# A state-space block with a quantised linear layer on one core: output products in other slots, GpSimd's steps dealt anew, another end for the last block

## The chip, the core and the metric

The kernel runs on one core of one Trainium2 chip. The metric is device time in microseconds, the median of the runs shown. TensorE (PE) does the matrix products, VectorE (DVE), ScalarE (ACT) and GpSimd (POOL) do the element work, and SyncE's queue (SP) issues nearly all DMAs.

## What is computed

For 2 sequences of 4096 tokens with 256 channels, in float32 (cut to what matters):

```python
x = u
n = layernorm(x)                                   # over the 256 channels
xBCzA = n @ W_in.T                                 # x 256, B 32*64, C 32*64, z 256, A 32
xBC = causal_conv4(xBCzA[..., :CONV_DIM]) + conv_b # four taps along the tokens
dt = softplus(A);  A_cum = cumsum(-dt)             # per head, in chunks
Y_diag = einsum(C, B, exp(segsum(-dt)), X)         # inside a chunk
Y_off  = einsum(C, states carried over chunks, exp(A_cum))
y = Y_diag + Y_off + D * X
x = x + (y * silu(z + z_bias)) @ W_out.T
x = x + quant4(layernorm(x)) @ quant4(weight).T + bias   # blocks of 32, power-of-two scales
```

## The kernel before

The tokens are cut into 16 blocks of 512. A block has 16 pairs of heads. Each engine has its own program, written out by hand; engines meet by semaphores alone, and nothing sorts the work again. A `Steps` object counts one semaphore through named steps, and `after(name, b)` is the value to wait for.

In a block, each engine goes through 18 slots: `FRONT` names what a slot projects, the pairs 0 to 9, "X" (the x channels of the next block), 10 to 12, "Z" (the gate of the next block), 13 to 15. A slot `v` has two halves. In the first, TensorE projects the pair's B channels into the bank pair psB; ScalarE takes taps 3 and 2 of the conv from it (`conv_last`, `conv_next`), VectorE taps 0 and 1 (`conv_first`), and GpSimd adds the two partial sums (`add_taps`, line 830, into BB). In the second, the same runs for the C channels in psC (into CC). psB and psC are single, so the next slot's projection waits until VectorE has read the last. Behind the projections a slot works on the pair of the slot before (`tokens`, `scores`, `states`, `decays`) and writes the outputs of the pair before that (`outputs`). Slot 11 and slot 15 follow "X" and "Z" and have no pair behind them.

Into these slots the rest is laid by `if v == ...`. For the block before (`b - 1`) that is the end part, in two halves of 256 tokens: SP loads y back (`load_c`), GpSimd makes four steps on it (`c_step`: "yo", "yd", "yx", "gate"), TensorE multiplies by W_out (`c_project`, line 1531), VectorE adds the residual (`c_res`) and takes the statistics, GpSimd the root (`c_root`), ScalarE normalises (`c_norm`), VectorE and GpSimd quantise in turn (`c_exponents`, `q_scale`, `q_clip`, `c_binade`, `round_up`, `round_down`, `q_times`), TensorE transposes and multiplies (`c_transpose`, `c_linear`), and VectorE adds (`c_out`, line 629). The second half of it runs into the block after next. For the next block it is `u_transpose`, `a_...` and `r_...` (step sizes and their sums, stored by `store_sums`), `h_weighted`, `l_root` and `l_norm` (the layernorm for two blocks ahead). Most of these share one bank, psG, so their order on TensorE is fixed by hand as well.

After the last block no slots are left: the second half of block 14 and all of block 15's end part run by themselves, step by step, behind `run_blocks`.

Of the kernel before, what the change touches and what calls it, by code (L numbers as in the profile page):

```python
# [5 lines left out]
ALU = mybir.AluOpType  # L6
# [4 lines left out]
P = 128  # L11
# [56 lines left out]
def build(nc, u, w_in, conv_w, conv_b, z_bias, d_skip, w_out, f_w, f_b, f_dw, f_da, constf, constb, out):  # L68
# [8 lines left out]
    with ExitStack() as ctx:  # L77
# [3 lines left out]
        def sem(name):  # L81
# [60 lines left out]
        XQT = sb("XQT", [P, 2 * KT, P], BF16)  # L142
        POW = sb("POW", [P, NSUB])
# [30 lines left out]
        psG = ps[3][:, 1, :]  # L174
        psN3 = psN.rearrange("n (a c) -> n a c", c=CS)
        psW = [ps[2][:, 0, :], ps[2][:, 1, :], psT]
        psGb = psG.bitcast(BF16)[:, 0:512]

# [30 lines left out]
        r_pool = Steps(sem("r_pool"), "tail p1 r1 p2 r2 p3 dm", lead=1)  # L209
# [14 lines left out]
        c_dve = Steps(sem("c_dve"), "res0 stats0 aggr0 res1 stats1 aggr1 amax0 expo0 step0 inv0 fac0 "  # L224
                                    "bits0 clamp0 up0 q0 amax1 expo1 step1 inv1 fac1 "
                                    "out0 bits1 clamp1 up1 q1 out1", lead=1)
        q_pool = Steps(sem("q_pool"), "xs0 clip0 xq0 xs1 clip1 xq1", lead=1)
        c_act = Steps(sem("c_act"), "xqt0 xqt1", lead=1)
        n_act = Steps(sem("n_act"), "norm0 norm1", lead=1)
        c_pe = Steps(sem("c_pe"), "wot0 wot1 xqt0 ffn0 xqt1 ffn1", lead=1)  # L230
        c_pool = Steps(sem("c_pool"), "yo0 yd0 yx0 gate0 yo1 yd1 yx1 gate1 var0 rstd0 shift0 var1 rstd1 shift1", lead=1)
# [3 lines left out]
        N_RC = 8  # L235

# [37 lines left out]
        def _(sync):  # L274
# [75 lines left out]
            def load_c(b):  # L350
# [7 lines left out]
                for half in range(2):  # L358
                    cols = slice(half * HT, (half + 1) * HT)
                    for ct in range(2):  # L360
                        pairs = yo_d[b].rearrange("j (s r) t -> s j r t", s=NSUB)[:, ct * (NP // 2):(ct + 1) * (NP // 2)]
                        for s in range(2):
                            sync.dma_start(YO[half][:, ct, s * P:(s + 1) * P],
                                           pairs[half * 2 + s, :, 0:16, :]).then_inc(ld_y, 16)
                    sync.dma_start(YD[half], yd_d[b].rearrange("(c p) t -> p c t", p=P)[:, :, cols]).then_inc(ld_y, 16)
                sync.wait_ge(c_dve.sem, c_dve.after("res1", b - 1))
                sync.dma_start(UC, u_v[b]).then_inc(ld_uc, 16)

            def store_c(b, half):
                sync.wait_ge(c_dve.sem, c_dve.after(f"out{half}", b))  # L370
                sync.dma_start(out_v[b][half], XR[half].rearrange("p (s d) -> p s d", s=2)).then_inc(st_out[half].sem, 16)

            def body(b, p, a=True, c=True, tail=True, ln=True):
                g0 = b * NP
                for v in range(SLOTS):
# [7 lines left out]
                    if v == 6 and a:  # L383
                        store_sums(b + 1)
# [10 lines left out]
                    if v == 1 and c:  # L395
                        load_c(b - 1)

# [1409 lines left out]
```

## Time and profile before

| what | value |
| --- | --- |
| median of 3 runs | 1868.48 us (1864.9 to 1870.42) |
| profiled execution: its time | 1866.58 us |
| profiled execution: its span | 1864.8 us |
| busy: TensorE, VectorE, ScalarE, GpSimd | 1654.1, 1383.8, 1335.8, 1210.9 us |
| share of the span | 89%, 74%, 72%, 65% |
| mean granted clock of TensorE | 0.971 |

The span runs from the first to the last instruction. The loop over blocks begins at about 65 us and ends at about 1800; what stands before it loads and prepares weights. A busy TensorE includes the filling of its pipeline.

### The profile page before, as it was taken

What the parts mean: (1) busy time and instruction counts of PE and PEld (TensorE: products, weight loads), DVE (VectorE), ACT (ScalarE), POOL (GpSimd) and SP (SyncE); (2) the same over time, 40 slices, a digit from 0 to 9 for tenths busy, and PEclk for the clock granted to TensorE, in tenths of its full rate; (3) what the DMA queues carried; (4) which work ended last, traced back from release to release, by engine and by line L of the source; (5) the groups of instructions that cost most, each with busy time, mean ns of one, the idle gap of its engine ahead of it and who ended that gap; (6) DMA issues with size and microseconds to landing.
All of it is one profiled execution on the core that took longest, in us unless ns stands there. A gap on an engine that the chain in (4) does not pass through costs nothing.

```text
span 1864.8 us, 83282 instructions
## 1 busy us (share of the span) xinstructions
PE 1654.1 (89%) x36194; PEld 1348.9 (72%) x36194; DVE 1383.8 (74%) x2623; ACT 1335.8 (72%) x2398; POOL 1210.9 (65%) x1208
## 2 busy tenths in 40 slices
PE   3888999999899999989999998999999999999963
PEld 2676877777777777777778777777877777787741
DVE  4676878787787878778787877878787777878652
ACT  5866787776778777677877777777777777777640
POOL 2454676757667675867767586776758677675743
PEclk8898999999999999999999999999999999999985
DMA  6010202121020212202021210202121020212111
GB/s 159 22 25 13 82 19 82 29 70 40 22 80 25 82 29 55 56 23 82 23 82 28 64 47 22 82 23 83 28 74 39 21 82 23 71 28 72 27 36 47
DMA packets 174052, 92.98 MB, mean 50 GB/s; under 512 B 78585, under 2 KB 169466, under 8 KB 173690
## 3 DMA queue, kind: packets, MB, share of 16 engines
q1 hardware_dynamic: 172420, 87.28, 16.8%
q8 instruction: 288, 4.72, 1.1%
q14 instruction: 74, 0.61, 0.1%
q10 hardware_dynamic: 1270, 0.38, 0.1%
HBM read 51.43 MB, written 36.18 MB: 47 GB/s over the span
## 4 chain that ended last, share of the span: by engine, by line
PE 43%; DVE 20%; ACT 17%; POOL 10%; issue 6%; SPq 2%; DMA 2%; ACTq 0%; POOLq 0%; DVEq 0%
PE ps L1411 23%; DVE TAP L517 5%; PE ps L1466 5%; ACT TAP L1108 5%; PE ps L1394 4%; PE ps L1443 3%; DVE CC L514 3%; PE ps L1454 3%; ACT BB L1100 3%; PE ps L1481 3%; POOL BB L830 2%; POOL CC L830 2%; DVE BB L514 2%; ACT CC L1100 2%; DVE MM L539 2%
## 5 line engine op out<-in xcount | busy, mean ns | idle before, releaser
L1411 PE MATMUL ps<-UT,WALL 128*128 128x260 f16 x6912 | 871.5, 276 | 52.1 <-DVE TAP L517 50.3
L1411 PEld LDWEIGHTS ps<-UT,WALL 128*128 128x128 f16 x6912 | 651.3, 98 | 178.7 <-DVE TAP L517 62.6
L830 POOL TENSOR_TENSOR BB<-BB,TAP 128x512 f32<-128x512 f32 x256 | 326.8, 1277 | 330.4 <-DVE TAP L517 326.5
L830 POOL TENSOR_TENSOR CC<-CC,TAP 128x512 f32<-128x512 f32 x256 | 326.2, 1274 | 141.1 <-DVE TAP L517 139.5
L517 DVE SCALAR_TENSOR_TENSOR TAP<-ps,PAR,TAP 128x512 f32<-128x512 f32 x544 | 403.8, 742 | 0.0
L1100 ACT ACTIVATE BB<-ps,PAR 128x512 f32<-128x512 f32 x256 | 199.5, 779 | 249.1 <-PE ps L1411 247.3
L1108 ACT ACTIVATE TAP<-ps,PAR 128x512 f32<-128x512 f32 x544 | 372.7, 685 | 2.8 <-POOL CC L830 2.8
L514 DVE SCALAR_TENSOR_TENSOR CC<-ps,PAR,CC 128x512 f32<-128x512 f32 x256 | 191.9, 750 | 183.9 <-ACT TAP L1108 182.9
L514 DVE SCALAR_TENSOR_TENSOR BB<-ps,PAR,BB 128x512 f32<-128x512 f32 x256 | 191.8, 749 | 152.2 <-ACT TAP L1108 148.0
L1100 ACT ACTIVATE CC<-ps,PAR 128x512 f32<-128x512 f32 x256 | 200.5, 783 | 95.3 <-PE ps L1411 94.2
L1466 PEld LDWEIGHTS ps<-CC,BB 64*64 64x64 f32 x8192 | 145.4, 134 | 96.1 <-issue 96.0
L1466 PE MATMUL ps<-CC,BB 64*64 64x64 f32 x8192 | 178.3, 224 | 39.1 <-POOL CC L830 38.3
L539 DVE TENSOR_TENSOR MM<-ps,LM 128x512 f32<-128x512 f32 x256 | 174.6, 682 | 16.0 <-ACT YSB L1124 15.5
L1118 ACT ACTIVATE LM<-ps 128x512 f32<-128x512 f32 x256 | 155.1, 606 | 33.9 <-PE ps L1454 32.8
L1394 PE MATMUL ps<-CF,BB 128*128 128x128 f32 x1024 | 159.3, 279 | 4.6 <-POOL BB L830 3.9
L1113 ACT ACTIVATE BTK<-ps 128x512 f32<-128x512 f32 x256 | 153.2, 598 | 1.2 <-PE ps L1394 1.2
L1394 PEld LDWEIGHTS ps<-CF,BB 128*128 128x128 f32 x1024 | 117.2, 142 | 20.0 <-POOL BB L830 8.9
L1443 PE MATMUL ps<-XW,BTK 128*32 128x32 f32 x8192 | 117.8, 199 | 0.5 <-ACT BTK L1113 0.5
L525 DVE TENSOR_TENSOR_SCAN SCR<-D,ps 128x144 f32<-128x144 f32 x256 | 113.9, 445 | 4.4 <-PE ps L1443 4.3
L1454 PE MATMUL ps<-RM,RS 73*64 73x128 bf16 x2048 | 106.4, 226 | 7.4 <-DMA RM<-cs_d 7.3
L1481 PE MATMUL ps<-CC,SCR 128*16 128x64 f32 x4096 | 111.5, 227 | 0.0
L1486 PE MATMUL ps<-MM,XD 128*32 128x64 f32 x4096 | 105.3, 221 | 0.0
(155 smaller groups left out, 2144.7 us busy)
## 6 DMA issues: line engine op xcount, KB each, us to landing
yo_d<-YSB SPq DMA_DIRECT2D x256, 64.0 KB
LNU<-in_L_attn_u SPq DMA_DIRECT2D x16, 512.0 KB, 4.9
yd_d<-YSB SPq DMA_DIRECT2D x256, 32.0 KB
EU<-ecs_d SPq DMA_DIRECT2D x32, 256.0 KB
YDO<-yo_d SPq DMA_DIRECT2D x128, 64.0 KB
YDO<-yd_d SPq DMA_DIRECT2D x32, 256.0 KB
EU<-in_L_attn_u SPq DMA_DIRECT2D x16, 512.0 KB
out<-XRB SPq DMA_DIRECT2D x32, 256.0 KB, 2.2
```

The costliest lines, as they stand in the source:

```text
L514: v_.scalar_tensor_tensor(halves(dst), tap(src, 0), par[:, 0:1], halves(dst), ALU.mult, ALU.add).then_inc(f_dve.sem, 1)
L517: v_.scalar_tensor_tensor(t, tap(src, 1), par[:, 1:2], t, ALU.mult, ALU.add).then_inc(f_dve.sem, 1)
L539: v_.tensor_tensor(halves(MM[:, :]), psS, halves(LM[:, :]), ALU.mult).then_inc(m_dve.sem, 1)
L830: g_.tensor_tensor(dst, dst, TAP[tile][:, :], ALU.add).then_inc(f_pool.sem, 1)
L1100: a_.activation(halves(dst), tap(src, 3), ACT.Identity, bias=par[:, 4:5], scale=par[:, 3:4]).then_inc(f_act.sem, 1)
L1108: a_.activation(halves(TAP[tile][:, :]), tap(src, 2), ACT.Copy, scale=par[:, 2:3]).then_inc(f_act.sem, 1)
L1394: return nc.tensor.transpose(dst, src, (ident if idt is None else idt))
L1411: i = mm(dst, w[:, k, wp, :], utp[:, k, up, cols], start=n == 0, stop=n == KT * len(PARTS) - 1, skip_group_check=quadrant)
L1443: i = mm(psN3[jn * 32:(jn + 1) * 32, :, 1 + 2 * sub:3 + 2 * sub], BTK[:, sub, jn * 32:(jn + 1) * 32], XW[:, sub, base:base + 32].rearrange ...
L1454: i = mm(out_t[half * Q:(half + 1) * Q, sub], RS[e][:, c8, :], RM[e][:, c8, :].rearrange("r (h l) -> r h l", h=2), start=True, stop=True)
L1466: i = mm(psS[half * Q:(half + 1) * Q, h, sub * Q:(sub + 1) * Q], BB[e][h * NS:(h + 1) * NS, t:t + Q], CC[g % 3][h * NS:(h + 1) * NS, t:t + ...
L1481: mm(psY[sub * 32:sub * 32 + 16, Q + half * Q:2 * Q + half * Q], SCR[:, j, :, 2 * sub + half], CC[g % 3][:, t:t + Q], start=True, stop=True)
```

## The change

TensorE: `c_project` of half 0 goes from slot 9 to slot 11, of half 1 from slot 11 to slot 15. VectorE's `c_res`, statistics, `c_exponents` and `c_out` of the halves follow, so that half 0 is done with in slots 11 to 17 and half 1 in 15 to 3 of the block after; `c_out(b - 1, 0)` goes into the first half of slot 17. GpSimd's steps are dealt anew over the slots, `h_weighted`, `l_root`, `r_first`, `r_rest`, the root and the scaling of half 1 among them. ScalarE's `a_weights` goes to the first half of slot 6, its wait ahead of "X" is for "yx1" in place of "gate1". On SP `store_sums` goes from slot 6 to slot 14, and `load_c` is dealt over slots 1, 2 and 3. For the last block the first channel half of y is loaded in slot 16 (`load_last(0)`), the gating and the whole quantiser run on VectorE (`e_gate`, `e_quantised`, lines 689 and 700 of the new text), the two halves use two banks (`psE`) and two tiles (`QXE`), and the last `outputs` stand ahead of the last transposes of block 14.

```diff
+        QXE = [QX[:, :], MM[:, :]]
+        psE = [psG, psT]
+        def bank(b, i):
+            return i if b == NBLK - 1 else 0
...
+                load_c_half(b, 0)
...
+            def load_last(ct):
+                b = NBLK - 1
+                for e in range(2):
+                    sync.wait_ge(st_y[e].sem, st_y[e].done((b * (NP // 2) + (NP // 2 if ct else 7 - e)) * YST_DMAS))
+                if ct == 0:
+                    sync.wait_ge(c_pe.sem, c_pe.after("wot1", b - 1))
+                    sync.wait_ge(a_pool.sem, a_pool.after("gz", b))
+                    for k in range(2):
+                        heads = ecs_d[b][k * (NH // 2):(k + 1) * (NH // 2)].unsqueeze(1)
+                        sync.dma_start(ECS[:, k, :], heads.broadcast_to([NH // 2, HD, T])).then_inc(ld_y, 16)
                 for half in range(2):
                     cols = slice(half * HT, (half + 1) * HT)
+                    for s in range(2):
+                        sync.dma_start(YO[half][:, ct, s * P:(s + 1) * P], ...
+                    sync.dma_start(YD[half][:, ct, :], yd_d[b][ct * P:(ct + 1) * P, cols]).then_inc(ld_y, 16)
+                if ct == 0:
+                    load_uc(b)
...
-                    if v == 6 and a:
+                    if v == 14 and a:
                         store_sums(b + 1)
...
+                    if v == 2 and c:
+                        load_c_half(b - 1, 1)
+                    if v == 3 and c:
+                        load_uc(b - 1)
+                    if v == 16 and not a:
+                        load_last(0)
...
+            def e_gate(b, p, i):
+                cols = slice(i * HT, (i + 1) * HT)
+                dve.wait_ge(ld_y, y_loaded(b))
+                e_then(v_.tensor_tensor(YO[i], YO[i], ECS[:, :, cols], ALU.mult), f"yo{i}")
+                e_then(v_.tensor_tensor(YO[i], YO[i], YD[i], ALU.add), f"yd{i}")
+                dve.wait_ge(h_pool.sem, h_pool.after("xs", b))
+                e_then(v_.tensor_tensor(YO[i], YO[i], XC[p][:, :, cols], ALU.add), f"yx{i}")
+                dve.wait_ge(a_pool.sem, a_pool.after("gz", b))
+                v_.tensor_tensor(YO[i], YO[i], GZ[p][:, :, cols], ALU.mult).then_inc(e_dve.sem, 1)
...
-                    if v == 17 and c:
-                        c_out(b - 1, 0)
-                    if v == 16 and c:
+                    if v == 17 and c:
                         c_exponents(b - 1, 1)
...
-                    if v == 5 and a:
-                        r_rest(b + 1)
+                    if v == 13 and a:
+                        r_rest(b + 1)
...
+                    if v == 9 and ln:
+                        l_root(b + 2)
                     if v == 9 and a:
                         r_chunks(b + 1)
...
                             if c:
-                                act.wait_ge(c_pool.sem, c_pool.after("gate1", b - 1))
+                                act.wait_ge(c_pool.sem, c_pool.after("yx1", b - 1))
...
-                    if v == 9 and c:
+                    if v == 11 and c:
...
                         c_project(b - 1, 0)
...
+            outputs(last, NP - 1, NG - 1)
             pe.wait_ge(c_dve.sem, c_dve.after("out0", last - 1))
             c_transpose(last - 1, 1)
-            outputs(last, NP - 1, NG - 1)
             c_linear(last - 1, 1)
```

TensorE in slot 15 of a block before: projections (L1411, twelve products each), outputs of pair 12 (L1481 and L1486), then slot 16's projection, tokens and the transposes of half 0 (IDB).

```order
L1411 MATMUL ps<-UT,WALL 128x260 x24
L1481 MATMUL ps<-CC,SCR 16x64 x8
L1486 MATMUL ps<-MM,XD 32x64 x8
L1411 MATMUL ps<-UT,WALL 128x260 x12
L1394 MATMUL ps<-CF,BB 128x128 x4
L1394 MATMUL ps<-IDB,XQ 128x128 x4
```

The same place now (L1490 is the projection, L1613 the output product).

```order
L1490 MATMUL ps<-UT,WALL 128x260 x12
L1613 MATMUL ps<-WOT,YDO 128x256 x4
L1490 MATMUL ps<-UT,WALL 128x260 x12
L1560 MATMUL ps<-CC,SCR 16x64 x8
L1565 MATMUL ps<-MM,XD 32x64 x8
L1490 MATMUL ps<-UT,WALL 128x260 x12
L1473 MATMUL ps<-CF,BB 128x128 x4
L1473 MATMUL ps<-IDB,XQ 128x128 x4
```

The product of half 1 stands between slot 15's two projections, with no pair's work in that slot.

GpSimd in slot 9 before: the sum into BB, the four operations of `l_root` (NBA, VEA, RSTDA), the step "gate" of half 1 (GZ), the sum into CC, then `r_chunks` (DM) and the sums of slot 10.

```order
L830 TENSOR_TENSOR BB<-BB,TAP 128x512
L834 TENSOR_SCALAR NBA<-MVA 128x4
L835 TENSOR_SCALAR VEA<-MVA 128x4
L837 TENSOR_TENSOR RSTDA<-VEA,POW 128x4
L839 TENSOR_TENSOR NBA<-NBA,RSTDA 128x4
L924 TENSOR_TENSOR YDO<-YDO,GZ 128x512
L830 TENSOR_TENSOR CC<-CC,TAP 128x512
L905 TENSOR_TENSOR DM<-AB,MK 128x128
```

The same place now, from the step "gate" of half 1 on.

```order
L1006 TENSOR_TENSOR YDO<-YDO,GZ 128x512
L912 TENSOR_TENSOR CC<-CC,TAP 128x512
L916 TENSOR_SCALAR NBA<-MVA 128x4
L917 TENSOR_SCALAR VEA<-MVA 128x4
L919 TENSOR_TENSOR RSTDA<-VEA,POW 128x4
L921 TENSOR_TENSOR NBA<-NBA,RSTDA 128x4
L987 TENSOR_TENSOR DM<-AB,MK 128x128
```

`l_root` has gone behind the step "gate" and behind the sum into CC.

VectorE behind the last slot before: rounding and output sum of block 14, then the residual and the statistics of block 15 (the gating isn't here).

```order
L612 SCALAR_TENSOR_TENSOR QX<-QM,QX 128x512
L615 SCALAR_TENSOR_TENSOR QX<-QM,QX 128x512
L629 TENSOR_TENSOR XRB<-ps,XRB 128x512
L575 TENSOR_TENSOR XRB<-ps,EU 128x512
L581 BN_STATS STC<-XRB 128x6 x2
```

The same place now.

```order
L669 SCALAR_TENSOR_TENSOR QX<-QM,QX 128x512
L683 TENSOR_TENSOR XRB<-ps,XRB 128x512
L693 TENSOR_TENSOR YDO<-YDO,EU 128x512
L694 TENSOR_TENSOR YDO<-YDO 128x512
L696 TENSOR_TENSOR YDO<-YDO,XC 128x512
L698 TENSOR_TENSOR YDO<-YDO,GZ 128x512
L693 TENSOR_TENSOR YDO<-YDO,EU 128x512
L694 TENSOR_TENSOR YDO<-YDO 128x512
L696 TENSOR_TENSOR YDO<-YDO,XC 128x512
L698 TENSOR_TENSOR YDO<-YDO,GZ 128x512
L627 TENSOR_TENSOR XRB<-ps,EU 128x512
L634 BN_STATS STC<-XRB 128x6 x2
```

The eight gating steps stand on VectorE, both halves ahead of the first residual.

## Rows read from the trace of the kernel before

**Rows 1.** Stretches: slots 0, 1, 8, 9, 10-12, 15 of block 9, the end.

```profile
core 0: us, PE busy (x) PEld busy (x) DVE busy (x) ACT busy (x) POOL busy (x), PEclk, DMA share, GB/s
1044.51:1051.52 7.01, 5.87 (x137) 4.70 (x137) 5.45 (x10) 4.36 (x8) 5.40 (x5) 1.00 0.07 18
1051.52:1057.10 5.58, 5.58 (x141) 4.77 (x137) 4.39 (x9) 4.43 (x10) 2.39 (x2) 1.00 0.24 71
1094.57:1099.70 5.13, 5.13 (x134) 4.32 (x131) 3.65 (x8) 3.54 (x6) 3.12 (x3) 1.00 0.08 21
1099.70:1106.58 6.88, 6.88 (x148) 5.79 (x141) 4.46 (x12) 4.08 (x8) 6.49 (x8) 1.00 0.08 21
1106.58:1122.49 15.91, 15.29 (x305) 12.60 (x299) 13.03 (x26) 12.90 (x24) 11.81 (x11) 1.00 0.14 39
1134.25:1139.31 5.06, 3.42 (x63) 2.75 (x57) 4.25 (x7) 3.91 (x8) 1.03 (x2) 1.00 0.10 25
1810.00:1864.80 54.80, 19.10 (x66) 10.73 (x66) 12.62 (x31) 3.79 (x8) 18.16 (x22) 0.56 0.19 60
```

**Rows 2.** Waits of the whole run: us in total, times, longest.

```profile
PE ps L1466 <- POOL CC L830: 38.3, 47, 1.8
...
PE ps L1394 <- DVE XRB L629: 14.8, 13, 1.1
...
PE ps L1394 <- ACT WDT L1176: 8.9, 13, 0.7
...
PE ps L1454 <- DMA RM<-cs_d: 7.3, 9, 1.9
```

**Rows 3.** Timeline of TensorE: `scores` in slot 13, and at the end.

```profile
1126.83 0.69 PE L1466 MATMUL ps<-CC,BB 64*64 64x64 f32 x32 [0.59 <-POOL CC L830]
...
1800.25 0.85 PE L1466 MATMUL ps<-CC,BB 64*64 64x64 f32 x32 [1.61 <-POOL CC L830]
```

**Rows 4.** Timeline of GpSimd in slot 9: start, us, engine, line.

```profile
1105.53 0.24 POOL L834 TENSOR_SCALAR NBA<-MVA 128x4 f32<-128x4 f32 x1
...
1107.43 1.27 POOL L924 TENSOR_TENSOR YDO<-YDO,GZ 128x512 f32<-128x512 f32 x1
1108.65 1.27 POOL L830 TENSOR_TENSOR CC<-CC,TAP 128x512 f32<-128x512 f32 x1
```

**Rows 5.** Timeline of ScalarE in slot 10: `l_norm`.

```profile
1110.46 1.09 ACT L1129 ACTIVATE LNU<-LNU,NBA,RSTDA 128x256 f32<-128x256 f32 x2
```

**Rows 6.** Timeline of all engines from the last slot to the end.

```profile
1803.79 0.69 DVE L539 TENSOR_TENSOR MM<-ps,LM 128x512 f32<-128x512 f32 x1 [1.58 <-ACT YSB L1124]
...
1808.52 0.63 PE L1481 MATMUL ps<-CC,SCR 128*16 128x64 f32 x16
...
1812.42 1.22 SPq L357 DMA_DIRECT2D EU<-ecs_d  x2
...
1819.17 0.46 SPq L365 DMA_DIRECT2D YDO<-yd_d  x1
...
1823.74 1.26 POOL L913 TENSOR_TENSOR YDO<-YDO,EU 128x512 f32<-128x512 f32 x1 [15.89 <-DMA YDO<-yd_d]
...
1829.30 3.75 PE L1531 MATMUL ps<-WOT,YDO 128*128 128x256 f32 x8 [15.23 <-POOL YDO L924]
...
1838.51 0.69 DVE L575 TENSOR_TENSOR XRB<-ps,EU 128x512 f32<-128x512 f32 x1 [3.56 <-PE ps L1531]
...
1840.19 0.65 DVE L594 TENSOR_REDUCE QE<-QX 128x16 f32<-128x512 f32 x1
...
1841.50 0.23 DVE L620 TENSOR_SCALAR QE<-QE,FS 128x16 f32<-128x16 f32 x1
...
1844.15 0.43 DVE L609 TENSOR_SCALAR QM<-QM 128x512 f32<-128x512 f32 x1
1844.61 0.69 DVE L612 SCALAR_TENSOR_TENSOR QX<-QM,QX 128x512 f32<-128x512 f32 x1
...
1856.57 0.58 PE L1394 MATMUL ps<-IDB,XQ 128*128 128x128 bf16 x4 [4.25 <-POOL XQ L943]
...
1861.45 0.69 DVE L629 TENSOR_TENSOR XRB<-ps,XRB 128x512 f32<-128x512 f32 x1 [6.16 <-PE ps L1548]
```

## What I predicted

> **What bounds the kernel now.** I read the stretches first, then the waits by engine, then single slots in the order of time, then the end. Slot 8 of block 9, a slot with no extras, lasts 5.13 us and TensorE is busy for 5.13 of it, while VectorE, ScalarE and GpSimd are busy for 3.65, 3.54 and 3.12 [rows 1]: in the loop TensorE is the bound, and what can be won there is its waits and nothing else. The reader should see in rows 1 that other slots are not like that: slot 0 has 5.87 busy of 7.01, slot 15 only 3.42 of 5.06, while slot 9 is full at 6.88 because it carries an output product. Rows 2 name what TensorE waits for in the whole run. The end is a different thing: from 1810 on TensorE works 19.1 of 54.8 us [rows 1], and there a single chain of dependent steps sets the time [rows 6].
>
> I make the sum against the profiled execution, 1866.6 us (span 1864.8), which lies 1.9 under the median of the runs, 1868.5. A block is 18 slots, and there are 16 blocks.
>
> **Terms that go.**
> Slot 0: the token transposes of the next block wait for the sum `c_out(b - 1, 0)` on VectorE (line 629), 13 times, 14.8 us [rows 2]. Slot 0 and slot 1 issue the same TensorE work, and slot 0 takes 7.01 against 5.58 [rows 1], so a wait of 1.14 costs 1.43. The change moves that sum ahead of the second half's conv work in slot 17, and takes `c_exponents(b - 1, 1)` from slot 16 to behind it. The sum then ends before slot 0 begins. 13 x 1.43 = 18.6.
> Slot 6: the transposes wait for `a_weights` on ScalarE, 13 times, 8.9 us [rows 2]. It moves to the first half of the slot, ahead of four activations. 8.9.
> Slot 4: TensorE waits for the row DMAs, 9 times, 7.3 us [rows 2]; they stand in SP's queue behind the thirteen loads of `load_c` in slot 1. The loads are now dealt over slots 1, 2 and 3, so at most seven stand together. 7.3. The sums' stores (five DMAs) go from slot 6 to slot 14, where SP issues no row load; the rows that need them are asked for in slot 17. I cost that at nothing; without that cover it would put some 3 us into slot 1.
> Slots 5 and 10: `scores` waits for GpSimd's sum into CC, in all 38.3 us in 47 times [rows 2]. Ahead of that sum stand today `h_weighted`, `r_rest`, `q_times` and `l_root`; the first, second and last go behind it or to slot 13. What stays is slot 13's 0.59 [rows 3], whose `c_root(b - 1, 0)` isn't moved, in 15 blocks (8.9), and the last block's slots without a projection (three times 1.61, [rows 3], 4.8). 38.3 - 8.9 - 4.8 = 24.6.
> Slot 9: it is 6.88 against 5.13 for slot 8 [rows 1], the output product. That product goes to slot 11, the one of slot 11 to slot 15. 15 x 1.75 = 26.2.
> Sum 85.6. A refill after a wait, 0.29 beyond it in slot 0, isn't in the three terms taken from waits; at half of it, for the some 40 waits of slots 5, 6 and 10, 6.0 (an estimate).
>
> **Terms that come.**
> Slot 15 takes 1.75 of product into 1.64 of idle [rows 1]: 15 x 0.1 = 1.6. The product stands ahead of the second projection, so ScalarE gets that projection 1.75 later; ScalarE is busy 3.91 of the 5.06 there [rows 1], a slack of 1.15, and behind it stands the sigmoid of the gate, then slot 16's first activation. Bounds 0 and 1.75; I take 0.5, close to the 0.6 by which the slack falls short: 14 x 0.5 = 7.0.
> Slots 10 to 12, a new wait: `l_root` moves from ahead of the step "gate" of half 1 and the sum into CC to behind both. GpSimd's three rows say that these two take 1.22 and 1.23 start to start [rows 4], so `l_root` ends 2.45 later after the same start. Today it ends at 1105.53 + 1.90 = 1107.4 and `l_norm` begins on ScalarE at 1110.46 [rows 4, 5]: a reserve of 3.0. Slot 9 is also 1.75 shorter, so ScalarE arrives 1.75 sooner. 3.0 - 2.45 - 1.75 = -1.2: ScalarE stands still in slot 10, waiting for GpSimd. Queued behind it there are the slot's second pair of activations, the decay mask's Exp and the copy of outputs; VectorE's second conv half waits for them, and TensorE's second projection of slot 11 and first of slot 12 for that. In 10 to 12 TensorE is busy 15.29 of 15.91 [rows 1], so its reserve is 0.62. Bounds: 0, and the whole 1.75 if the wait for "gate" that ScalarE loses brings it there earlier still. I take 0.8 net for 13 blocks (1 to 13, those with both steps): 10.4.
> Sum 19.0. The loop: -85.6 - 6.0 + 19.0 = -72.6.
>
> **The end of the last block.** Today the last outputs start at 1808.52, behind the transposes of block 14's second half, though their operand MM was ready at 1803.79 + 0.69 = 1804.48 [rows 6]. The change puts the outputs first: 4.0 earlier. Then SP issues the loads from 1812.42, the last of both halves at 1819.17 [rows 6]; of these twelve steps and one more, six stay behind the last store, at 0.6 and 0.46 some 3.4 in place of the 7.2 to 1819.6. GpSimd starts at 1823.74; it would start 4.0 + 3.8 = 7.8 earlier, and the queue that holds half the bytes should land sooner than the 4.6 after the last issue; I take 9.2 (bounds 7.8 and 10.5, where the sum c_out of block 14 on VectorE, about 1813.5, ends last).
> From there the old chain runs 1823.74 to 1864.80, 41.1. The new one: four steps of the first half on VectorE, at 0.72 start to start (as 1844.61, [rows 6]), 2.9; two products one after the other at 3.75 each with the second half's steps hidden beside the first, 7.4; residual, stats and aggregates, 1838.51 to 1840.19, 1.7; then two quantiser passes on VectorE alone, each five small operations (1840.19 to 1841.73, 1.54), three of the kind of 1844.15 at 0.46 and four of 1844.61 at 0.72, 5.8, so 11.6; transposes to the output sum, 1856.57 to 1861.45, 4.9; the rest to the end, 3.35. Together 31.85, so 9.2 less. The first half's normalisation and linear layer are hidden beside the second quantiser pass. End: -18.4.
>
> At half clock a product takes 3.75 [rows 6], in the loop 1.75 [rows 1], and the granted clock of this stretch is 0.56 [rows 1]; TensorE stood idle 15.23 ahead of the first product [rows 6]. In the new order that idle is about 5 us (from the linear layer of block 14 to the first half's four steps). The Trainium skill (TensorE: Matmul & The Clock Gate, Part 1) says that the throttled state is the default and activity releases it. By the rule the products could run at the higher level.
>
> **The sum.** 1866.6 - 72.6 - 18.4 = 1775.6, so 1776.
>
> **Rivals.**
> (a) The ScalarE queue isn't held up, neither in slot 10 nor behind the sigmoid: for it speaks that idle of an engine that isn't the bound costs nothing; against it that all three other engines are in one ring with two banks. 1776 - 17.4 = 1759.
> (b) GpSimd becomes the bound of slots 5 to 9. It holds two sums and two steps a slot there, at 1.22 to 1.27 each [rows 4], 4.9 to 5.1 of a bare 5.13; slot 9 has 6.49 busy of 6.88 today [rows 1] and becomes 1.75 shorter. If each of the five slots is 0.5 longer in 14 blocks: +35, 1811. Against it: its steps have a slot or more until they are due.
> (c) The granted clock stays high at the end: two products at 1.75 and a linear layer at about half, -5.3, 1771.
> (d) TensorE's waits only move: the loop keeps its length, the end alone is won. 1866.6 - 18.4 = 1848. Against it: slot 15's idle is filled with work that TensorE must do anyhow.
> (e) Slower: the new wait on `l_root`. It decides if `l_root` ends 7.0 us later than I have it in each of 13 blocks (91 / 13), more than a whole bare slot of GpSimd backlog at slot 9. In slot 8 GpSimd is busy 3.12 of 5.13 today [rows 1], which speaks against it. Time from 1870 up, about 1880.
> (f) Neither the loop nor the end gains, since the moved work only waits elsewhere: 1866.
>
> **Chances.** Forecast 0.52, (a) 0.15, (b) 0.17, (c) 0.08, (d) 0.05, (e) 0.02, (f) 0.01. A difference under 0.3%, 5.6 us, couldn't be told from none. Faster: 0.52 + 0.15 + 0.17 + 0.08 + 0.05 = 0.97, same 0.01, slower 0.02. The range takes in (a) and (c) and reaches to the middle of (b): 1755 to 1808.
>
> **What would show it.** Slot 0 as long as slot 1; slot 9 as long as slot 8; slot 15 still about 5.1 but full; no wait on line 629's successor, on the weights' copy or on the rows. `l_norm` on ScalarE waiting for GpSimd's NBA, 1 to 2 us in each of 13 blocks, and slots 10 to 12 between 16 and 17. From the last load to the end about 32 us. Wrong I'd be if TensorE still waits for CC in slots 5 to 9 (then b), or if the last block's loads land later than VectorE is ready by more than 2 us.

## The result and the profile after

The changed kernel takes 1768.5 us (median of 4 runs, 1766.3 to 1770.7) against 1867.1 for the kernel before (4 runs on the same chip); the ratio is 0.9475, with a 95% interval of 0.945 to 0.950. The profiled execution took 1766.25, its span 1764.4. The prediction said 1776, so 7.5 us of the gain are missing in it.

The stretches of block 9, with the columns of [rows 1]: slots 0, 8, 9, 10 to 12, 15, and slots 16 and 17, which rows 1 lacks; last, the end from the last `scores` on.

```profile
998.36:1003.94 5.58, 5.58 (x142) 4.77 (x137) 5.41 (x14) 4.43 (x9) 2.48 (x3) 1.00 0.09 23
1044.67:1049.80 5.13, 5.13 (x134) 4.32 (x132) 3.65 (x8) 3.54 (x6) 3.12 (x3) 1.00 0.08 21
1049.80:1054.98 5.18, 5.18 (x140) 4.37 (x133) 4.48 (x12) 4.03 (x8) 5.02 (x5) 1.00 0.11 29
1054.98:1071.52 16.54, 15.41 (x304) 12.40 (x299) 11.76 (x23) 12.58 (x24) 13.57 (x15) 1.00 0.13 38
1083.29:1088.37 5.08, 5.08 (x71) 4.19 (x65) 4.33 (x8) 3.17 (x6) 1.03 (x2) 1.00 0.21 49
1088.37:1094.32 5.95, 5.13 (x112) 4.02 (x105) 4.24 (x9) 5.92 (x10) 5.65 (x5) 1.00 0.06 17
1094.32:1101.54 7.22, 7.22 (x146) 5.50 (x146) 5.00 (x9) 5.80 (x11) 6.83 (x9) 1.00 0.03 6
...
1719.29:1764.40 45.11, 22.06 (x206) 13.69 (x206) 26.10 (x56) 5.23 (x10) 5.43 (x11) 0.58 0.13 41
```

Slot 0 is as long as slot 1 was, slot 9 as long as slot 8, and slot 15 is no longer than before but TensorE now fills it (5.08 busy of 5.08, before 3.42 of 5.06). Slots 10 to 12 have grown from 15.91 to 16.54.

The waits of the whole run; the waits for `c_out` (line 629 before), the weights' copy and the rows [rows 2] have no successor among them.

```profile
PE ps L1490 <- DVE TAP L567: 30.9, 49, 3.8
...
ACT LNU L1204 <- POOL NBA L921: 24.2, 15, 1.8
...
PE ps L1545 <- POOL CC L912: 14.7, 31, 1.9
...
PE ps L1473 <- POOL XQ L1025: 8.9, 16, 2.3
...
PE ps L1522 <- ACT BTK L1188: 4.8, 15, 0.5
```

The wait for `CC` fell from 38.3 us in 47 times to 14.7 in 31. The second row is the new wait that the prediction worked out: `l_norm` on ScalarE waits for `l_root` on GpSimd. In the timeline of block 9's slots 10 and 11 it can be followed through four engines, in the order of the rows: GpSimd ends `l_root`, ScalarE's `l_norm` starts behind it, VectorE stands idle for 3.08 until ScalarE's tap for its second conv part is there, and TensorE's second projection of slot 11 waits for VectorE.

```profile
1059.86 0.20 POOL L921 TENSOR_TENSOR NBA<-NBA,RSTDA 128x4 f32<-128x4 f32 x1
...
1060.09 1.09 ACT L1204 ACTIVATE LNU<-LNU,NBA,RSTDA 128x256 f32<-128x256 f32 x2 [1.67 <-POOL NBA L921]
...
1062.46 0.75 DVE L564 SCALAR_TENSOR_TENSOR XC<-ps,PAR,XC 128x512 f32<-128x512 f32 x1 [3.08 <-ACT TAP L1183]
...
1063.92 1.50 PE L1490 MATMUL ps<-UT,WALL 128*128 128x260 f16 x12 [0.57 <-DVE TAP L567]
```

The end, in the timeline: the last `scores` (1719.29), the last outputs, the first gating step, now on VectorE, the products, the start of the first quantiser pass and the last sum.

```profile
1719.29 0.89 PE L1545 MATMUL ps<-CC,BB 64*64 64x64 f32 x32 [1.62 <-POOL CC L912]
...
1723.70 0.63 PE L1560 MATMUL ps<-CC,SCR 128*16 128x64 f32 x16 [1.39 <-DVE MM L589]
...
1732.96 0.69 DVE L693 TENSOR_TENSOR YDO<-YDO,EU 128x512 f32<-128x512 f32 x1 [0.30 <-DMA YDO<-yd_d]
...
1735.97 5.73 PE L1613 MATMUL ps<-WOT,YDO 128*128 128x256 f32 x16 [4.12 <-DVE YDO L698]
...
1744.51 0.69 DVE L648 TENSOR_REDUCE QE<-QX 128x16 f32<-128x512 f32 x1 [0.92 <-ACT QX L1220]
...
1761.13 0.69 DVE L683 TENSOR_TENSOR XRB<-ps,XRB 128x512 f32<-128x512 f32 x1 [4.36 <-PE ps L1633]
```

From the last `scores` to the gating were 1823.74 - 1800.25 = 23.5 us [rows 3, 6]; now 13.7. From the gating to the span's end were 41.1; now 1764.4 - 1733.0 = 31.4.

Slot by slot, from the first projection of a slot to that of the next in TensorE's timeline, mean of blocks 2 to 13, us:

| slots | 0 | 4 | 5 | 6 | 9 | 10-12 | 13-14 | 15 | 16 | 17 | all 18 |
|---|---|---|---|---|---|---|---|---|---|---|---|
| before | 7.01 | 5.89 | 6.76 | 6.49 | 6.88 | 15.94 | 11.77 | 5.05 | 5.46 | 7.98 | 108.6 |
| after | 5.58 | 5.43 | 5.35 | 5.76 | 5.20 | 16.53 | 11.77 | 5.08 | 5.94 | 7.22 | 103.3 |
| difference | -1.43 | -0.46 | -1.41 | -0.73 | -1.68 | +0.59 | 0.00 | +0.03 | +0.48 | -0.76 | -5.3 |

### The profile page after: what moved, and what is told of

It is laid out like the page before. It is cut to its first block, busy times and chain, and to the rows that moved or that the text cites. A ratio compares the mean times of both kernels' runs of the same rounds, so it can differ in the third digit from the quotient of the medians.

```text
span 1764.4 us, 83285 instructions
## 1 busy us (share of the span) xinstructions
PE 1640.6 (93%) x36194; PEld 1341.1 (76%) x36194; DVE 1371.8 (78%) x2637; ACT 1328.4 (75%) x2398; POOL 1194.4 (68%) x1194
## 3 DMA queue, kind: packets, MB, share of 16 engines
q1 hardware_dynamic: 172452, 87.28, 17.9%
## 4 chain that ended last, share of the span: by engine, by line
PE 58%; DVE 12%; ACT 12%; POOL 11%; issue 6%; DMA 1%; SPq 0%; ACTq 0%; POOLq 0%; DVEq 0%
PE ps L1490 29%; PE ps L1545 6%; PE ps L1473 5%; PE ps L1522 4%; DVE TAP L567 4%; ACT TAP L1183 3%; PE ps L1533 3%; POOL BB L912 3%; PE ps L1560 3%; PE ps L1633 2%; POOL CC L912 2%; PE ps L1565 2%; ACT BB L1175 2%; PE ps L1613 2%; DVE BB L564 1%
## 5 line engine op out<-in xcount | busy, mean ns | idle before, releaser
L1490 PE MATMUL ps<-UT,WALL 128*128 128x260 f16 x6912 | 867.3, 275 | 34.5 <-DVE TAP L567 30.9
L1490 PEld LDWEIGHTS ps<-UT,WALL 128*128 128x128 f16 x6912 | 647.5, 98 | 159.4 <-DVE TAP L567 46.8
L1545 PE MATMUL ps<-CC,BB 64*64 64x64 f32 x8192 | 178.7, 224 | 14.8 <-POOL CC L912 14.7
L1522 PEld LDWEIGHTS ps<-XW,BTK 128*32 128x32 f32 x8192 | 89.5, 112 | 22.7 <-issue 6.4
```

Source lines behind the costliest of these rows:

```text
L1490: i = mm(dst, w[:, k, wp, :], utp[:, k, up, cols], start=n == 0, stop=n == KT * len(PARTS) - 1, skip_group_check=quadrant)
L1522: i = mm(psN3[jn * 32:(jn + 1) * 32, :, 1 + 2 * sub:3 + 2 * sub], BTK[:, sub, jn * 32:(jn + 1) * 32], XW[:, sub, base:base + 32].rearrange ...
L1545: i = mm(psS[half * Q:(half + 1) * Q, h, sub * Q:(sub + 1) * Q], BB[e][h * NS:(h + 1) * NS, t:t + Q], CC[g % 3][h * NS:(h + 1) * NS, t:t + ...
```

## Experiments

All of them start from the changed kernel (1768.5 us) and state its difference. Ratios are to the kernel before on the same chip, with 95% intervals; 1 us is 0.0005 of it. The runs were made on four chips, on which the kernel before took 1865.2 to 1867.6 us, so a difference of 2 us or less says nothing, and the differences below can be off by as much: by the ratios those of the parts undone are 0.4 to 2.1 us larger. Slot lengths are steadier (slots 1, 3 and 8 agree within 0.06 us in all runs of the changed kernel and its variants), and they decide where times lie close.

**Parts undone.** First ScalarE's weights, back in the second half of slot 6.

```diff
-                    if v == 6 and a:
-                        a_weights(b + 1, 1 - p)
...
                         a_logs(b + 1)
+                    if v == 6 and a:
+                        a_weights(b + 1, 1 - p)
```

> One part undone: ScalarE's `a_weights` stands in the second half of slot 6 again. Theory of the prediction (term of slot 6): the transposes of slot 6 wait for this copy again, 8.9 us over the run, so 1777. Rival (waits only move; the transposes now wait for `XQ` in any case): under 3 us, 1768 to 1771.

1777.0 us, ratio 0.9532 [0.952, 0.955]: +8.5. The wait is back with the numbers of [rows 2]:

```profile
PE ps L1473 <- ACT WDT L1255: 8.9, 13, 0.7
```

The term of slot 6 holds: it is 6.50 long and not 5.76, so 8.9 us of waiting were 13 x 0.74 = 9.6 us of the blocks.

The output sum back behind scan and masked scores in slot 17:

```diff
-                    if v == 17 and c:
-                        c_out(b - 1, 0)
...
+                    if v == 17 and c:
+                        c_out(b - 1, 0)
                     if v == 17 and c:
                         c_exponents(b - 1, 1)
```

> One part undone: VectorE runs `c_out` of the first half in the second half of slot 17 again, behind scan and masked scores, with `c_exponents` of the second half behind it. Theory of the prediction (term of slot 0): the transposes of slot 0 wait for it again, 13 x 1.43 = 18.6 us, so 1787. Rival (only the order of the exponents mattered, or slot 0 is held by another wait): under 4 us, 1768 to 1772.

1786.7 us, ratio 0.9582 [0.957, 0.960]: +18.2, for 18.6 expected. TensorE's wait for line 629's successor is 12.9 us in 13 times, and slot 0 is 6.79 long and not 5.58: a wait of 0.99 costs 1.21, where the prediction had 1.43 for 1.14. The term of slot 0 holds, and its refill, 0.22 for 0.29.

The loads of the output stage together in slot 1:

```diff
                     if v == 1 and c:
                         load_c(b - 1)
-                    if v == 2 and c:
                         load_c_half(b - 1, 1)
-                    if v == 3 and c:
                         load_uc(b - 1)
```

> One part undone: the queue issues all loads of the output stage in slot 1 again, not spread over slots 1 to 3; the sums' parts are still stored in slot 14. Theory of the prediction (term of slot 4): the bfloat16 products wait for their rows in slot 4 again, 7.3 us over the run, so 1776. Rival (the rows came late because of the sums' parts stored in slot 6, or GpSimd's order covers it): under 2 us, 1768 to 1770.

1774.2 us, ratio 0.9511 [0.950, 0.953]: +5.7, for 7.3. The wait for the rows is back, in five blocks and not nine:

```profile
PE ps L1531 <- DMA RM<-cs_d: 3.8, 5, 1.5
```

The prediction's term is right in kind and a little large.

GpSimd's extras back in slots 4 and 5:

```diff
+                    if v == 4:
+                        pool.wait_ge(f_pool.sem, f_pool.after("b", tv))
+                        h_weighted(b, p)
+                    if v == 5 and a:
+                        r_rest(b + 1)
                     if v == 5 and tail:
                         q_times(b - 2, 1)
...
-                    if v == 13 and a:
-                        r_rest(b + 1)
...
-                    if v == 4:
-                        h_weighted(b, p)
+                    if v == 4 and a:
+                        r_first(b + 1)
...
-                    if v == 12 and a:
-                        r_first(b + 1)
```

> One part undone: GpSimd runs `r_first`, `h_weighted` and `r_rest` in slots 4 and 5 again (the store of the sums' parts stays in slot 14, the gating as changed). Theory of the prediction (term of slots 5 and 10): slot 5 waits for `CC` again and is 6.76 and not 5.35 us long, 13 x 1.41 = 18 us, while the waits of slots 12 and 13 (0.3 each) go: 1778 to 1787. Rival (GpSimd's order costs nothing by itself; slot 5 waited because of the gating): 1766 to 1771.

1800.4 us, ratio 0.9648 [0.963, 0.966]: +31.9, more than either theory. TensorE's wait for `CC`:

```profile
PE ps L1546 <- POOL CC L912: 37.6, 35, 1.9
```

Slot 5 is 7.23 us long, longer than before the change (6.76), and slots 12 and 13 keep their waits, which I had thought were the price of the move. So the move bought slot 5 for nothing. Slots 4 and 5 together take 12.65 us here, and they took 12.65 before (5.89 and 6.76): with GpSimd's extras back, all that slot 4 gains by the earlier rows is lost again in slot 5, so the two parts can't be priced one by one. Of the 31.9, some 27 lie in the blocks (105.1 against 103.3, 15 times); the first block is 4.1 longer, but its length differs by as much among the other runs.

All loads of the last block behind its last stores:

```diff
-                    if v == 16 and not a:
-                        load_last(0)
...
+            load_last(0)
             load_last(1)
```

> One part undone: all loads of the last block's output stage are issued behind its last stores, none in slot 16. Theory of the prediction (term of the end): the last load lands 9.2 us later (7.8 to 10.5), and everything behind it too: 1777.7 (1776 to 1779). Rival (the last load follows the last store whatever lies ahead of it): under 2 us, 1768 to 1770.

1773.5 us, ratio 0.9512 [0.949, 0.953]: +5.0. The last `scores` start at 1721.83 there, and then the last outputs and the gating:

```profile
1725.44 0.63 PE L1559 MATMUL ps<-CC,SCR 128*16 128x64 f32 x16 [1.36 <-DVE MM L588]
...
1740.26 0.69 DVE L692 TENSOR_TENSOR YDO<-YDO,EU 128x512 f32<-128x512 f32 x1 [5.86 <-DMA YDO<-yd_d]
```

The gating starts 18.4 behind the last `scores`, against 13.7 with the early loads and 23.5 before. So the early loads give 4.7 at least; what is left is put down to the order (outputs ahead of block 14's transposes), which this run keeps and no run undoes alone. The last outputs start 8.3 behind the last `scores` before [rows 3, 6], 3.6 in this run and 4.4 in the changed kernel (the `scores` themselves took 0.85, 0.69 and 0.89). By these rows the order is worth 3.9 to 4.7 and the loads the other 4.7 to 5.9. My expectation put both into one figure.

The second product into a slot with a pair:

```diff
-                    if v == 15 and c:
+                    if v == 14 and c:
                         ...
                         c_project(b - 1, 1)
```

> The second product of the output stage (8 matmuls, 1.7 us with what follows it) stands in slot 14, which has a pair behind it, and not in slot 15, which has none; VectorE's part stays where it is. Theory of the prediction (a slot without a pair is held by the engines behind TensorE and takes the product at 0.1 us): slot 14 grows by 1.7 less its own wait of 0.24, slot 15 stays at 5.05, so 14 x 1.5 = 21 us, 1789. Rival (only the earlier waits counted, the place of the product doesn't): 1766 to 1771.

1783.6 us, ratio 0.9563 [0.955, 0.958]: +15.1. Slot 14 grows by 1.3 and slot 15 stays at 5.05 without the product, so the product was hidden in slot 15. But slot 16 gives 0.48 back, for 0.25 more in slot 17, which I had not expected. TensorE's wait for `BTK` in slot 16 is gone there, so what slot 16 had lost is the price of the product in slot 15.

**The two prices of the change.** `l_root` one step earlier:

```diff
-                        c_step(b - 1, "gate", 1 - p, 1)
+                        c_step(b - 1, "gate", 1 - p, 0)
...
-                    if v == 8 and c:
-                        c_step(b - 1, "gate", 1 - p, 0)
-                    if v == 9 and ln:
+                    if v == 8 and ln:
                         l_root(b + 2)
+                    if v == 9 and c:
+                        c_step(b - 1, "gate", 1 - p, 1)
```

> GpSimd runs `l_root` one step earlier, in the second half of slot 8; the product `gate0` moves to the first half of slot 9 and `gate1` to its second half. Theory of the prediction (ScalarE's wait on `l_root` holds its queue up, slots 10 to 12 grew from 15.5 to 16.5 us by it): `l_norm` finds its statistics ready, the 24.2 us of idle time ahead of it fall under 3, and the kernel loses about 13 x 1.0, so 1755 us; up to 3 us of that may come back as a wait on `CC` in slot 10, since the sum of slot 9 comes 0.3 us later. Rival (the engine that waits is not the one that sets the end, rival (a) of the prediction): the idle time goes and the time stays, 1766 to 1771.

1765.2 us, ratio 0.9458 [0.944, 0.948]: -3.3, of 13 expected, and within the intervals not apart from the changed kernel. The slots tell more. ScalarE's wait is gone and slot 11 falls from 6.32 to 5.08, its length before the change. But slot 10 grows by 0.59:

```profile
1060.80 0.69 PE L1545 MATMUL ps<-CC,BB 64*64 64x64 f32 x32 [0.50 <-POOL CC L912]
```

Slots 10 to 12 together: 16.07, against 16.53. Slots 11 and 12 win 1.05, the price of the wait, and what now stands ahead of GpSimd's sum takes half of it back, since that sum had had no reserve.

`XQ` ahead of the sum of slot 15:

```diff
+                    if v == 15 and c:
+                        q_times(b - 1, 0)
                     if front == "X":
...
-                    if v == 15 and c:
-                        q_times(b - 1, 0)
```

> GpSimd forms `XQ` of the first half ahead of the sum `BB` in slot 15 and not behind it, in a stretch of 4 us in which it is idle. Theory (TensorE sets the end, so each wait that its row shows is time): the wait of the transposes in slot 16, 8.9 us in the run, goes; 14 x 0.44 = 6 us, so 1762. Rival (the next thing is as late: the scores that wait for `BTK` in slot 16 take the time over): 1767 to 1769.

1768.1 us, ratio 0.9483 [0.947, 0.950]: no difference. The wait for `XQ` goes, the wait for `BTK` grows from 0.31 to 0.49, one of 0.23 for VectorE's taps comes up, and slot 16 stays at 5.94. The rival holds.

With it, the three steps of the sigmoid each half a slot earlier:

```diff
-                    if v == 15 and a:
-                        a_exp(b + 1, 1 - p)
+                    if v == 15 and a:
+                        a_sigmoid(b + 1)
...
-                    if v == 15 and a:
-                        a_sigmoid(b + 1)
+                    if v == 14 and a:
+                        a_exp(b + 1, 1 - p)
+                    if v == 15 and a:
+                        a_sigmoid_end(b + 1)
```

> `XQ` ahead of the sum of slot 15, as in the earlier run that gave nothing, and besides the three steps of the sigmoid on ScalarE each one half slot earlier (first exponential at the end of slot 14, logarithm in the first half of slot 15, second exponential in its second half). Theory of the prediction (term of the sigmoid: ScalarE behind slot 15 is late by it, 0.5 in 14 blocks, bounds 0 and 1.75): both waits of slot 16 go, 14 x 0.75 = 10 us, 1758. Rival (slot 16 is held by ScalarE's other work or by VectorE): 1765 to 1769.

1767.5 us, ratio 0.9473 [0.945, 0.950]: again none. Slots 15, 16 and 17 of block 9:

```profile
1083.39:1088.47 5.08, 5.08 (x71) 4.18 (x65) 4.33 (x8) 4.12 (x7) 2.07 (x4) 1.00 0.19 48
1088.47:1093.70 5.23, 5.00 (x110) 4.03 (x104) 4.24 (x9) 5.03 (x9) 3.96 (x4) 1.00 0.07 19
1093.70:1101.59 7.89, 7.32 (x150) 5.51 (x147) 5.09 (x9) 5.92 (x11) 7.50 (x10) 1.00 0.02 6
```

Slot 16 is 0.7 shorter and slot 17 is 0.7 longer than in the changed kernel (5.95 and 7.22). The price in slot 16 was there, but it was no price of the run: slots 15 to 17 take 18.2 together either way. GpSimd's rows and one of TensorE show where it went:

```profile
1090.93 1.27 POOL L912 TENSOR_TENSOR CC<-CC,TAP 128x512 f32<-128x512 f32 x1 [1.19 <-DVE TAP L567]
1092.16 2.22 POOL L928 TENSOR_TENSOR XW<-XD,WDT 64x512 f32<-64x512 f32 x2
1094.46 1.27 POOL L912 TENSOR_TENSOR BB<-BB,TAP 128x512 f32<-128x512 f32 x1
...
1095.78 0.66 PE L1478 MATMUL ps<-CF,BB 128*128 128x128 f32 x4 [0.57 <-POOL BB L912]
```

GpSimd's sum into `CC` starts 7.54 us behind slot 15's start, as in the changed kernel (1090.83 - 1083.29), though it no longer has `XQ` right ahead of it: it now waits 1.19 for VectorE's taps, where it waited 0.18. Behind it `a_weighted` (XW) and the sum into `BB` follow nearly without a gap, so that sum is no earlier, and TensorE waits for it in slot 17 instead.

**What slot 17 gained.** GpSimd gets back there an operation of `q_scale`'s size. The addition computes nothing that is used.

```diff
+            def extra(b):
+                g_.tensor_tensor(split(DUM[:, :]), split(DUM[:, :]), DUX[:, :].unsqueeze(2).broadcast_to([P, 2 * NQB, QB]),
+                                 ALU.mult).then_inc(dum.sem, 1)
...
+                    if v == 17 and c:
+                        extra(b)
```

> GpSimd gets back in slot 17 an operation of the size of `q_scale`, which stood there before the change, in front of the sum into `CC`; it works on a buffer that nobody reads, so nothing waits for its result. Theory on the part of the gain that the prediction's sum lacks (slot 17 and the front wait of slot 0 behind it, 7.98 to 7.22 us): the sum into `CC` and what follows is late by it, 14 x 0.75 = 10.5 us, 1779. Rival (slot 17 got shorter by VectorE's and ScalarE's new order there): 1767 to 1770.

1769.5 us, ratio 0.9484 [0.947, 0.950]: +1, and slot 17 stays at 7.22. `q_scale` was not what slot 17 was rid of.

**Better versions.** All late sums and activations taken together:

```diff
-                    if v == 5 and tail:
-                        q_times(b - 2, 1)
...
-                        c_step(b - 1, "gate", 1 - p, 1)
...
+                    if v == 15:
+                        h_skip(b, p, 1)
+                    if v == 15 and c:
+                        q_times(b - 1, 0)
...
+                    if v == 14:
+                        h_skip(b, p, 0)
...
+                    if v == 5 and tail:
+                        q_times(b - 2, 1)
                     if v == 5 and c:
                         c_step(b - 1, "yo", 1 - p, 0)
...
+                    if v == 8 and ln:
                         l_root(b + 2)
+                    if v == 9 and c:
+                        c_step(b - 1, "gate", 1 - p, 0)
...
-                        h_skip(b, p, 0)
-                    if v == 11:
-                        h_skip(b, p, 1)
+                        c_step(b - 1, "gate", 1 - p, 1)
```

and ScalarE's three steps as above.

> All of GpSimd's late sums and ScalarE's late activations taken together: `l_root` in slot 8, `gate0` and `gate1` behind the sums of slots 9 and 10, both `h_skip` in slots 14 and 15 (GpSimd has idle stretches there), `XQ` of the first half ahead of the sum of slot 15 and of the second half behind that of slot 5, the three steps of the sigmoid each one half slot earlier. Theory (every wait that TensorE still shows in the loop is time once its whole chain is freed, and it comes back only where another engine has no room): slots 10 to 12 -1.0, slot 13 -0.3, slot 6 -0.28, slot 16 -0.75, together -2.3 in 13 to 14 blocks, so 1737. Rival (each wait is replaced by the next one of the ring of engines, as with `XQ` alone): -0.4 a block at most, 1762 to 1768.

1750.7 us, ratio 0.9385 [0.936, 0.941]: -17.9, the fastest kernel here, 116.9 us under the one before. It gained in two places of four: slots 10 to 12 are 15.47 (-1.06) and slot 6 is 5.38 (-0.38), but slots 13 and 14 still take 11.77 and slots 15 to 17 18.3. In slots 10 to 12, where the wait and its follower both went, TensorE is nearly full:

```profile
1045.96:1061.43 15.47, 15.14 (x305) 12.59 (x299) 11.73 (x23) 12.78 (x24) 10.91 (x10) 1.00 0.15 41
```

On top of it, a new order for slots 14 to 17 (cut to its core; `c_transpose` of the first half and the second product also move behind the second projection):

```diff
+                        round_down(c_then(b - 1), "0")
-                        c_res(b - 1, 1)
...
-                    if v == 15 and a:
+                    if v == 16 and a:
                         a_weighted(b + 1, 1 - p)
-                    if v == 16 and a:
+                    if v == 17 and a:
                         a_gate(b + 1, 1 - p, 0)
                         a_gate(b + 1, 1 - p, 1)
```

> The combined version, and besides a new order for slots 14 to 17, whose lengths only traded with each other in the earlier runs: VectorE takes `round_down` of the first half behind slot 15's first conv part and `c_res` of the second half behind its second; the product of slot 15 and the transposes of slot 16 stand behind the second projection; GpSimd's `a_weighted` and `a_gate` come one slot later, so that the sums into `CC` and `BB` of slots 15 and 16 go first. Theory (slots 15 to 17 are held by what VectorE and GpSimd do ahead of the conv sums, waits of 0.58 and 0.43 in the combined version): both waits go, -0.9 in 14 blocks, 1738. Rival (these slots are held by the sum of GpSimd's work, or by ScalarE, whose order is kept): 1747 to 1754, the waits at other places of the same slots.

1757.3 us, ratio 0.9415 [0.939, 0.944]: 6.6 slower than the combined version, or 5.6 by the ratios, as it ran on another chip. Slots 15 to 17 do fall, from 18.3 to 17.75, but slot 0 rises from 5.58 to 6.75. Neither theory had that; its rows stand in the last section.

## Why the prediction was nearly right, and where it was not

The forecast (a TensorE-bound loop that gets back its waits and one product) holds; 1768.5 lies in the range, 7.5 under the point. In a whole block of 108.24 us TensorE was busy 100.59; now it is 100.28 of 103.14: the gain of the loop is its idle time and nothing else. Rival (d), waits that only move, falls by the four parts undone: +8.5, +18.2, +5.7 and +31.9. Rival (b) falls too: slots 5, 7, 8 and 9 show no wait for `CC`, slot 6 one of 0.28. The measured time leaves nothing of (e) and (f).

- **Terms that go.** Slot 0: 13 x 1.43, as predicted. Slot 6: 0.73 net of the new wait, 9.5 for 8.9. Slot 4: 13 x 0.46 = 6.0 for 7.3. Slots 5 and 10: the wait for `CC` fell by 23.6 for 24.6, but there two errors offset each other: slot 13 keeps 0.31 of its 0.59, and slot 6 got the 0.28. The refill: slots 5, 6 and 10 gained 1.41, 0.73 and 0.33 a block, 0.45 more than their waits fell, so 13 x 0.45 = 5.9 for 6.0. Slot 9: 15 x 1.68 = 25.2 for 26.2.
- **Slots 10 to 12.** The computed reserve of -1.2 became a wait of 1.67 in block 9, and the stretch came out at 16.5, inside the 16 to 17 named. Slot 10 won 0.33 by its own wait, so the new wait cost about 0.9, for 0.8.
- **The step that failed: "Bounds 0 and 1.75; I take 0.5 ...: 14 x 0.5 = 7.0"** for the sigmoid behind slot 15. Its mechanism is there, slot 16 grew by 0.48 and gives that back when the product leaves slot 15. But I put it into the sum as if slot 17 were fixed, and had no term for that slot. Slot 17 fell by 0.76, so slots 15 to 17 together gave 14 x 0.25 = 3.5 us back where the sum took 1.6 + 7.0. Of the 0.76, 0.28 is a wait for `BB` that is gone, as it seems because slot 16 is longer (it is back, with 0.13 and 0.57, in the runs with the product in slot 14 and with the earlier sigmoid, where slot 16 is short), and 0.31 is another wait, of the last section. These 12 us are more than the whole miss; the term should have been worked out for the three slots at once. The runs show that they trade with each other: 18.2 with or without the earlier sigmoid, and in the run with the product in slot 14 still 18.0, though TensorE was busy only 15.75 of that.
- **The end.** 19.4 for 18.4. From the last `scores` to the gating 9.8 less for 9.2; its parts, 4.0 for the order of the outputs and 5.2 for the loads, came out at 3.9 to 4.7 and 4.7 to 5.9. The chain behind it took 31.4 for 31.85, and that this is so near is in part luck: the products were 1.7 shorter, while VectorE's wait of 0.92 for the normalised half (1744.51) was no part of the sum, which had called the first half's normalisation hidden.
- **Rival (a)**, a ScalarE queue that isn't held up, falls by `l_norm`'s row and by the run with `l_root` earlier, where slot 11 got 1.24 shorter.
- **Rival (c), the clock.** A part of it happened, 1.7 of its 5.3 us. TensorE's idle ahead of the products fell from 15.23 to 4.12, and the granted clock stood at 0.50 until 1740 and at 0.97 in the next 2 us, the last of the two products:

```profile
1738.00:1740.00 2.00, 2.00 (x7) 1.55 (x6) 0.75 (x2) 0.00 (x0) 0.00 (x0) 0.50 0.00 0
1740.00:1742.00 2.00, 1.70 (x8) 1.17 (x6) 1.71 (x6) 0.00 (x0) 0.23 (x1) 0.97 0.00 0
1742.00:1750.00 8.00, 0.00 (x0) 0.00 (x0) 6.64 (x17) 2.18 (x4) 2.49 (x7) 0.81 0.00 0
...
1752.00:1764.00 12.00, 7.39 (x32) 3.54 (x31) 5.26 (x9) 0.60 (x1) 0.00 (x0) 0.50 0.14 45
```

The two products took 5.7 for 7.4 forecast (and 3.5 at the higher level); the linear layers behind them ran at 0.50 again, after 8 us in which TensorE did nothing (third row).

What holds slots 15 to 17 at 18 us is settled in part only. It is not `XQ`, the sigmoid or `q_scale`, each of which moved alone or in pairs without effect. By the rows of the run with the earlier sigmoid it is the string of sum, `a_weighted` and sum on GpSimd, which starts no sooner there than in the changed kernel. No run moves `a_weighted` alone; the reordered run, which moves it with much else, has 17.75.

## What to carry to other kernels

Where one engine is the bound, its waits can be summed slot by slot, and the terms that go came out within a fifth here; but a delay that is passed on must be priced over all slots up to the next full one, not in the slot where it shows. Before an operation is put ahead of another to end a wait, look at the reserve of what then comes later: `l_root` alone won half of its price in slots 10 to 12, and with GpSimd's products moved out of the sums' way all of it. Two waits in neighbouring slots may share a price, as slots 4 and 5 did. A small instruction's duration is worth comparing with its twins in the same kernel, since a stall inside an instruction is in no list of waits.

## What I had not expected of the hardware

VectorE's operations on 16 elements in `c_exponents` take two very different times. In the groups of the kernel before, the first two of three alike operations have means of 418 and 606 ns, the third 175 (count, busy us, mean ns):

```profile
L596 DVE TENSOR_SCALAR QE<-QE 128x16 int32<-128x16 int32 x33 | 20.0, 606 | 1.1
...
L595 DVE TENSOR_SCALAR QE<-QE 128x16 int32<-128x16 int32 x33 | 13.8, 418 | 1.1
...
L598 DVE TENSOR_SCALAR QE<-QE 128x16 int32<-128x16 int32 x33 | 5.8, 175 | 1.1
```

In the changed kernel all three means are 174 or 175. The means of the kernel before mix two kinds: in the 14 cases in which the first two run beside `a_gate` on GpSimd they take about 0.75 and 1.19 us, in the other 19 about 0.17. The timeline shows one of the 14, in slot 17: GpSimd runs the two products of `a_gate` from 1148.37 on, 1.25 us each, so they end at about 1149.62 and 1150.87; VectorE's first two operations end just behind them, at 1149.67 and 1150.90.

```profile
1148.37 2.50 POOL L877 TENSOR_TENSOR GZ<-GZ,EU 128x512 f32<-128x512 f32 x2
...
1148.92 0.75 DVE L595 TENSOR_SCALAR QE<-QE 128x16 int32<-128x16 int32 x1
1149.71 1.19 DVE L596 TENSOR_SCALAR QE<-QE 128x16 int32<-128x16 int32 x1
1150.93 0.17 DVE L598 TENSOR_SCALAR QE<-QE 128x16 int32<-128x16 int32 x1
```

Those 1.6 us lie ahead of VectorE's conv part, and TensorE's first projection of slot 0 waits 0.31 for it there. The change moved `c_exponents` of the second half behind `a_gate`, and this wait is gone: with the wait of 0.28 for `BB`, it makes up most of slot 17's 0.76. That part of the gain I had not seen. The stall also lay ahead of `c_out` there, so a little of slot 0's wait may have been its doing: with `c_out` moved back but no such stall, that wait was 0.99 and not 1.14. The last run brought the meeting back by accident, when `a_gate` went to slot 17, and shows its price:

```profile
1097.00 2.51 POOL L959 TENSOR_TENSOR GZ<-GZ,EU 128x512 f32<-128x512 f32 x2
1097.55 0.76 DVE L649 TENSOR_SCALAR QE<-QE 128x16 int32<-128x16 int32 x1
1098.34 1.19 DVE L650 TENSOR_SCALAR QE<-QE 128x16 int32<-128x16 int32 x1
1099.57 0.17 DVE L652 TENSOR_SCALAR QE<-QE 128x16 int32<-128x16 int32 x1
...
1101.38 1.50 PE L1495 MATMUL ps<-UT,WALL 128*128 128x260 f16 x12 [1.07 <-DVE TAP L567]
```

The same 0.76 and 1.19, and TensorE now waits 1.07 in front of slot 1, nearly all of the 1.17 by which slot 0 grew. No run of the changed kernel has `c_exponents` alone moved back beside `a_gate`, so its share of the 0.76 is argued from these rows and not measured by itself. The Trainium skill (SBUF — State Buffer, Who interferes with whom) says that VectorE's `tensor_scalar` can run in a mode that takes the ports it shares with GpSimd, and that whichever of the two engines issues first then has them for its whole instruction, while the other is fully blocked. The ends above agree to 0.05 us; that the operations run in this mode no row shows.

Not every GpSimd instruction blocks them from its start, though. In the combined version the same operations run beside `h_skip`, which takes 1.59 us, and the first ones are as fast as alone:

```profile
1071.09 1.59 POOL L952 TENSOR_SCALAR XC<-XC,DSK 128x512 f32<-128x512 f32 x1
...
1071.84 0.17 DVE L650 TENSOR_SCALAR QE<-QE 128x16 int32<-128x16 int32 x1
1072.05 0.17 DVE L652 TENSOR_SCALAR QE<-QE 128x16 int32<-128x16 int32 x1
1072.26 0.46 DVE L674 TENSOR_SCALAR QE<-QE,FS 128x16 f32<-128x16 f32 x1
```

But the last takes 0.46, where it takes 0.23 alone, and ends at 1072.72, again just behind GpSimd's instruction (1072.68). So it is in all 15 blocks of that run: in 8 this operation and in the other 7 the one before it (0.65 for 0.17) ends 0.03 behind `h_skip`, and what started 0.75 us into it or sooner isn't held up. The rule of the Trainium skill (SBUF — State Buffer, Who interferes with whom) has the whole instruction; if the operations run in that mode, these rows differ from it, as the block covers only the later part of the recorded instruction. So what to look at is the pair of instructions in the timeline, and when each of them starts.
